# Thirteen columns, 58 apart, instead of eleven, 68 apart, fetched row by row by the sync engine

**Trace summary.** The page is one execution under the profiler, slowest core; times in us unless marked ns, Lnnn a source line. Parts: engine busy times, 40 slices in busy tenths (PEclk is TensorE's granted clock), DMA queues, the critical chain, the costliest instruction groups (busy, mean ns, idle before and its releaser), DMA issues. The chain is left out here.

```text
span 8194.6 us, 122996 instructions
## 1 busy us (share of the span) xinstructions
PE 5516.2 (67%) x23182; PEld 3799.0 (46%) x23182; DVE 5744.2 (70%) x15020; ACT 3356.8 (41%) x10639; POOL 6010.5 (73%) x6371
## 2 busy tenths in 40 slices
PE   7778747666666667777677775566655555787775
PEld 4445424333444444444444443344444444566664
DVE  8998668888666666667666675455544444799997
ACT  3334357777455552334333442000001111566665
POOL 5777767777677777777677776777777777677774
PEclk9999988888898888999899998788865555789997
DMA  2112144444222225444444445544433332222221
GB/s 85 59 61 69 60 133 119 120 122 113 72 64 64 65 62 150 121 121 121 127 134 121 121 120 136 119 119 118 117 92 62 62 62 60 52 54 54 53 53 39
DMA packets 642642, 748.93 MB, mean 91 GB/s; under 512 B 263263, under 2 KB 502003, under 8 KB 641747
## 3 DMA queue, kind: packets, MB, share of 16 engines
q0 software_dynamic: 237328, 566.29, 25.7%
q1 hardware_dynamic: 404275, 174.62, 8.6%
q10 hardware_dynamic: 272, 0.14, 0.0%
HBM read 615.75 MB, written 124.77 MB: 90 GB/s over the span
## 5 line engine op out<-in xcount | busy, mean ns | idle before, releaser
L968 DVE TENSOR_TENSOR acc<-acc,ps 128x256 f32 (+3 forms) x4662 | 1746.1, 375 | 1495.7 <-PE ps L2041 1191.6
L1313 POOL DMA_INDIRECT rows<-table_gcn,index_dst x1944 | 1857.7, 956 | 660.5 <-issue 550.0
L2041 PE MATMUL ps<-rows,hot 128*128 128x256 f32 (+2 forms) x5452 | 1504.8, 411 | 1112.0 <-DMA rows<-table_gcn,index_dst 397.5
L2041 PEld LDWEIGHTS ps<-rows,hot 128*128 128x128 f32 x5452 | 1097.4, 249 | 1497.6 <-issue 615.8
L1928 ACT ACTIVATE ut<-u,fld 128x128 f16<-128x128 f16 x1568 | 541.8, 392 | 1516.5 <-DVE u L1976 1486.3
L1313 POOL DMA_INDIRECT rows<-table_gat,index_dst x830 | 785.8, 947 | 289.4 <-issue 257.0
L1313 POOL DMA_INDIRECT rows<-table_mean,index_src x782 | 741.0, 948 | 249.5 <-issue 226.9
L1313 POOL DMA_INDIRECT rows<-table_lin,index_dst x782 | 739.8, 946 | 247.5 <-issue 237.3
L1267 PE MATMUL ps<-prod,hot 128*128 128x257 f32 x1564 | 597.2, 501 | 359.2 <-DVE acc L968 188.2
L2020 PE MATMUL ps<-prod,ut 128*128 128x392 f16 x3136 | 726.3, 359 | 0.7 <-ACT ut L1928 0.7
L1313 POOL DMA_INDIRECT hot_v<-table_gcn,index_dst x570 | 545.2, 957 | 173.8 <-issue 158.3
(11 more groups left out here) (455 smaller groups left out, 10881.8 us busy)
## 6 DMA issues: line engine op xcount, KB each, us to landing
fld<-dst_rows SPq DMA_DIRECT2D x98, 544.0 KB, 4.3
fetch_rows<-table_gcn SPq DMA_DIRECT2D x2304, 1.0 KB
rows<-table_gcn,index_dst POOLq DMA_INDIRECT x1944
prod<-table_gcn SPq DMA_DIRECT2D x1920, 1.0 KB
table_gcn<-acc SPq DMA_DIRECT2D x147, 128.0 KB
fld<-left_rows SPq DMA_DIRECT2D x147, 128.0 KB
pay<-dst_rows SPq DMA_DIRECT2D x832, 1.0 KB
rows<-table_gat,index_dst POOLq DMA_INDIRECT x830
```

Source lines behind the costliest of these rows:

```text
L968: c.nc.vector.tensor_tensor(to, to, product, ALU.add).then_inc(c.added.sem, 1)
L1313: pool.indirect_dma_start(to(q, j), None, table, bass.IndirectOffsetOnAxis(ap=c.idx[k][:, t:t + 1], axis=0)).then_inc(c.gathered[q % per]. ...
L2041: product_ = pe.matmul(c.ps[:, bank(q, j), 0:used], c.hot[:, r % 2, j, :], of_rows, start=t <= SUMMED, stop=t < SUMMED or t == TC - 1)
```

**Timings so far.**

| what | value |
|---|---|
| time, median of 3 runs | 8176.57 us (8173.89 to 8184.83) |
| the profiled execution, its own time | 8196.48 us |
| its span, mean granted TensorE clock | 8194.6 us, 0.848 |
| busy: PE, DVE, ACT, POOL | 67%, 70%, 41%, 73% |
| gathers of the four convolutions by POOL | 1944 + 570 + 570 |
| rows fetched by SP | 2304 + 1920 + 768 + 640 |
| first and last start of a gather in the fourth convolution | 5044.4 us, 6013.5 us |
| first store of the stage behind it (SP L1866) | 6025.94 us |

**Task.**

```python
def _gcn_conv(x, W, b, src, dst, norm, n_nodes):
    h = x @ W
    msg = h[src] * norm[:, None]
    out = jax.ops.segment_sum(msg, dst, num_segments=n_nodes)
    return out + b
...
for W, b, a, g, beta in layers:          # three layers
    c = _gcn_conv(h, W, b, src, dst, norm, n_nodes)
    c = c * jax.nn.sigmoid(a)
    c = _layernorm(c, g, beta)
    h = jax.nn.elu(c)
return _gcn_conv(h, W3, b3, src, dst, norm, n_nodes)   # the fourth
```

**Change tried.** The first fetched column and the distance between two of them go from 68 to 58. `FETCHED` then holds 58, 116, ..., 754 (13 columns) where it held 68, 136, ..., 748 (11). All else follows from the two numbers.

```diff
 SUMMED = NCH - G8                      # 776
-FETCH_FIRST, FETCH_STEP = 68, 68
+FETCH_FIRST, FETCH_STEP = 58, 58
 FETCHED = tuple(range(FETCH_FIRST, SUMMED, FETCH_STEP))
 FETCH_EACH = 8
```

**Outcome.** The edit cost 3.0% of the run time.

| | before | after |
|---|---|---|
| time, median | 8175.23 us (8171.54 to 8184.83, 4 runs) | 8429.39 us (8418.65 to 8430.99, 4 runs) |
| ratio to before | | 1.0304, 95% interval 1.0291 to 1.0317 |
| the profiled execution: span, clock | 8194.6 us, 0.848 | 8428.0 us, 0.845 |
| convolution 1, 2, 3, 4 | 989.7, 988.7, 989.6, 982.2 us | 1032.5, 1052.5, 1051.6, 1058.5 us |
| the four together | 3950.2 us | 4195.0 us |

The change made the kernel 254 us slower. A convolution is counted here from the first store that SP issues for it to the first that it issues for the stage behind it. The four convolutions lost 245 us by the profiles, and the rest of the program nothing. The profiled execution of the kernel before is the slow end of its times (8196.5 us where the median is 8175.2), so losses that are read against its profile may be a few us too small.

What follows compares the result with a forecast made beforehand. GpSimd's gathers were taken to set the pace, with SP as slow or slower at distance 58. The fourth convolution adds 48 us, the others -2, giving 8222 us, range 8182 to 8258.

Steps and rivals of the forecast that it cites:

- a slowdown of 48 us in the fourth convolution: Fourth convolution: SP's last fetch comes later than the ring hides, ending about 6069 instead of 6026 us, plus 5 us waits.
- what bounds the kernel, and who takes over: Where the change acts: GpSimd gathers without pause, 1.26 us a column; at period 58 it needs 72 us, SP 73.
- eight of them are worth 10 us: GpSimd's path: two gathers fewer in each of four convolutions, 8 x 1.26 = 10 us taken away.
- the start of the fourth convolution's turns: Fourth convolution: SP's turns start only at 5152 us, held by the table of places.
- what follows the last fetch there: Fourth convolution: TensorE and VectorE run the last 28 columns at 0.75 us, 21 us, then a tail of some 12 us.
- small lags, hidden by the ring: First three convolutions: SP starts its turns on time, the ring of gathered columns absorbs its lags; -2 us in sum.
- SP's work for its 193 units: Fourth convolution after the change: SP's units take 762 us and turn changes 120, 882 us in all, without any slack.
- The rest of a turn: SP's time in a turn besides its units of fetched rows, taken as about 2.6 us, 120 us in the fourth convolution.
- The 5 us of forced waits: Fourth convolution: SP is forced to wait, adding 5 us to the later end.
- 57 of slack: Fourth convolution before the change: SP has 764 us of work in the 821 us to its last fetch, 57 us to spare.

**Why the prediction was wrong.**

The prediction was 8222 us, with a range up to 8258, from a slowdown of 48 us in the fourth convolution and nothing in the others. Measured were 8429.39 us, 254 us more than before.

**The main cause** is SP's issue time. SP, the sync engine, issues a DMA for each of the 128 rows of a fetched column, and the change gives it 13 such columns in each convolution instead of 11. That work alone takes SP longer than GpSimd needs for the 57 gathers between two of them: 74 us a column in the first three convolutions and 76 in the fourth, against 57 x 1.2555 = 71.6. So TensorE waits for the fetched rows, and GpSimd for TensorE. With two rows per DMA, the same columns and the same bytes, the kernel took 8169.3 us, 10 us less than before. About 112 us of the 254 are time in which SP stands still on top of its work: in program order it waits for a store that hangs on TensorE, which hangs on SP. With only that store one turn later in SP's program (a turn is what SP issues for one of the 49 bins) these waits were gone and the kernel took 8317.5 us (one execution). The other 142 us are the work itself.

**Right: what bounds the kernel, and who takes over.** The prediction said that GpSimd's gathers set the pace, that eight of them are worth 10 us, and that a period of 58 columns makes SP as slow as GpSimd or slower. With the number of SP's DMAs halved the kernel was faster by 10 us (2 to 17).

**Right within a few us: the start of the fourth convolution's turns** (109 us in, both before and after), and what follows the last fetch there (33 us forecast, 31.9 measured).

**Wrong, and the step that failed: "In the first three convolutions ... I expect small lags, hidden by the ring, and about nothing in sum."** They lost 42.8, 63.8 and 62.0 us, 169 us where -2 was forecast. Two things were put at nothing there.

- The waits. Two more columns are 131 us more of work in the turns of the second convolution (890 instead of 759), and before SP waited 104 us in them. But only 64 us of the waits went; 41 stayed. They are no slack: SP waits for a point that lies a fixed number of columns ahead of where TensorE stands, and TensorE stands where SP has left it. So behind most of the late columns there is a wait, 12 in this convolution, although SP is the engine that everything waits for. In the first three convolutions these waits are 26, 41 and 41 us, and with the store one turn later, which took them away, the three gave back 26, 41 and 41.5.
- The lag of the work alone. The prediction compared SP's last fetch with GpSimd only in the fourth convolution. In the second the turns start 77.5 us in, the work takes 890 us, and the last fetch would be out 967 us in; with the waits it was 1008. GpSimd alone would have come to that column at about 932 us (742 gathers of 1.2555 us). The ring of gathered columns hides little of this: with the waits the last fetch was 76 us behind and the convolution lost 64, without them 34 behind and 23 lost, 11 or 12 us hidden in both. The 34 and the 23 are measured, with the store one turn later.

**Wrong in size: the fourth convolution**, 76 us instead of 48. Its last fetch is out 1027 us in, not 992. The term that was mis-sized is SP's work for its 193 units (a unit is 8 rows) and 46 turns there, 882 us in the prediction and 917 measured. A unit was taken as 3.95 us and is 4.23 from start to start, 816 instead of 762 us: the 15.94 us read for four units hold only three of the gaps between them. The rest of a turn was taken as 2.6 us and is 2.2, 101 instead of 120. The 5 us of forced waits did not come, as SP waited 0.2 us in these turns. For the kernel before the same prices gave 764 us of work and 57 of slack, where the trace has 788 of work and 33 of waits. (By its own terms the last fetch comes at 5152 + 882 = 6034 us, and not at 6036.)

**The bare work by itself.** With the first fetched column at 68 and the distance still 58, so that SP has the same work and each column is needed ten columns later, the kernel took 8284.2 us, and SP's waits in the second convolution's turns fell from 41 to 4 us; with the later store as well, it took 8274.8 us with 1 us of waits. So 97 us over before remain as work alone. 60 us of that, by the profiles, are in the fourth, where the turns start late and a column's work is 76 us against GpSimd's 71.6, so that SP cannot make up for it.

**The edge is steep.** SP's measured work for a column is 89% of GpSimd's time for a period at a distance of 68 (759 us / 10.2 columns = 74.5 of 84.1), 95% at 63 (74.2 of 77.8) and 103% at 58 (73.7 of 71.6) in the first three convolutions, and 92%, 99% and 106% in the fourth. The kernel took 8179.8, 8203.1 and 8429.4 us.

"DMA: Bandwidth & Descriptors", a page of the Trainium skill, says under "Issuing engines are not separate DMA queues" that issuing from several engines only saves the issue time on the sequencer, "usually small relative to the DMA itself". This kernel is a case where it is not small: SP is held 0.53 us for each row of 1 KB, the load of its number included, and one column's rows hold it 68 us, where TensorE can use the column 1.1 to 1.7 us after the last of them and GpSimd issues a column in 1.26 us. The page's advice under "Rules for kernel authors", to join many small transfers, agrees with the run in which each DMA takes two rows.

Not tried: whether an earlier table of places in the fourth convolution would take away the 60 us there, and whether half of the rows issued from another queue would let 13 columns pay.

**What to carry to other kernels.**

An engine that only issues DMAs has no busy share in the page. Count its work over a whole stage from the timeline, from start to start and without its waits, and compare it with the bounding engine's time for the same stretch. The kernel before stood at 89% of it (92% in the fourth convolution); 95% (99%) cost 23 us, and 103% (106%) cost 254 us, 25 times the gain sought.

Waits of an in-order engine are slack only if what it waits for doesn't wait for it. Where SP feeds TensorE and also waits for a result of TensorE's, part of the wait stays when the load grows, and adds to the period; moving the waiting instruction one turn later gave back 112 us for one changed number. Where the fetched columns were needed ten columns later, the waits were gone already, and the same move gave at most 9 us.

**What the runs showed of the hardware.**

- SP's DMA instruction with addresses in registers takes 224 to 228 ns by the trace (least and median), for 0.5 and 1 KB alike. From one row to the next it is 0.41 us, as register operations (37 and 29 ns each) lie between, and with the load of the eight row numbers of a unit (0.79 us by the median) a unit takes 4.23 us, 0.53 us a row. A DMA of two rows takes 233 to 237 ns, and a unit of four of them 2.59 us: the second row is nearly free for the issuer.
- 256 more single-row reads in a convolution, issued by SP, did not disturb the gathers of GpSimd: a gather took 946 ns by the median in the second convolution, with 11 columns fetched 949.
- In the second convolution of the changed kernel TensorE started on each of the 13 fetched columns 1.1 to 1.7 us after SP had issued its last row.
